# Rounds as hardware loops, and a transpose moved ahead of a split, in a gated graph network on one core

## The chip, the core and the metric

The kernel runs on one core of a Trainium2 chip. The metric is the device time of one execution in microseconds. It took 878.74, 881.6 and 881.85 us in three executions; their median is 881.6.

A core has five engines with a queue of instructions each: TensorE (PE in the profile; its weight loads are shown apart as PEld), VectorE (DVE), ScalarE (ACT), GpSimd (POOL) and SyncE (SP), which only issues DMAs here. They are ordered among each other by semaphores alone.

## The reference

x has 128 graphs of 64 nodes with 256 features, adj is one 64x64 matrix of zeros and ones.

```python
h = relu(layernorm(x))
q, k, v = h @ Wq.T, h @ Wk.T, h @ Wv.T
rel = adj.T * (q @ k.T)                  # per graph
x = x + (rel / norm(rel, axis=2)) @ v
h = relu(layernorm(x)); h_start = h
for _ in range(3):
    a = adj @ h                          # in_mat and out_mat are both adj
    av = concat([a, a])
    z = sigmoid(av @ w3.T + b3 + h @ u3.T + bu3)
    r = sigmoid(av @ w4.T + b4 + h @ u3.T + bu3)
    c = tanh(av @ w5.T + b5 + (r * h) @ u5.T + bu5)
    h = (1 - z) * h + z * c
x = x + h
```

## The kernel before, in words

The 8192 tokens are 16 groups of 512 tokens (eight graphs). Two groups make a pair; there are 8 pairs (PAIRS). The state h of a group is held with its features on the partitions, as two tiles of 128x512 (c = 0, 1). Each fp32 product is made of fp32r parts: a value is split into hi (a copy of ScalarE, rounded) and lo (VectorE's difference, L986), and a product takes three matmuls (`product`, L433 to L435).

One step of one group is a window w, 48 in all. While group X of a pair is in one window, group Y has the next, so that windows alternate between two sets of buffers (s = w % 2). A window on TensorE is: `reset_gate_h` (12 matmuls of u3 into gate), `reset_gate_a` (8 on a_hi, then 4 on a_lo, all L438), `candidate_a` (12 of w5 into cand), `update_gate` (12 of w3 - w4 into gate), `candidate_rh` (12 of u5 on r*h), and `adjacency` (L590, 64 small products with adj, two graphs at a time, which prepare the other group's next window in the PSUM tile fea). ScalarE makes the sigmoids r_s and z_s, the tanh c_s, and hi copies; VectorE makes rh, rh_lo, d_s, and in `update` the new state: product, difference, transpose.

`adjacency` needs the state with tokens on the partitions. VectorE transposes blocks of 32x32 (`turn_half`, L1197, two halves), SP writes h_turned to HBM and reads it back in another order (`turn_state`, L275 and L252), and ScalarE copies h_back to t_s (`take_back`). SP's write waits for both halves of the transpose (h_is_turned).

a_lo is read by PE's last four matmuls of `reset_gate_a` and is written by VectorE's `split_a`, half by half (e = 0, 1), when adjacency and ScalarE's a_hi are done. PE waits there for fea_taken of both halves (L625).

A round is six windows, k = 1, 2, 3, 4, 5 and the next pair's 0. In between, two groups of the next pair go through the attention: normalise, a turn through HBM (`turn_hx`), `queries`, `values` and `scores_by_set` in k = 2 and k = 4, `weighted_sum` at the start of k = 3 and k = 5. The end of a group's three steps is `final` (L1166), which adds the state to the input and lets SP store it; for one of the two groups it stands at the end of the round on VectorE. A start part of its own comes ahead of the first round, and five windows without attention follow the seventh.

The order on each engine is the order of the Python calls. On SP and POOL the rounds are a loop of the hardware (`sp.Fori` L352, `pool.Fori` L413), whose waits are against register values worked out from i. On PE (L754), ScalarE (L975) and VectorE (L1380) they are a Python loop over i, so that all seven rounds are written out as instructions, and each wait has a constant.

Of the kernel before, what the change touches and what calls it, by code (L numbers as in the profile page):

```python
# [32 lines left out]
def gated_graph_kernel(nc, x, adj, adj_t, wq, wk, wv_t, w3_t, b3, u3_t, bu3, w4_t, b4, w5_t, b5,  # L33
# [12 lines left out]
    PAIRS = G // 2  # L46
# [29 lines left out]
    with ctx:  # L76
# [3 lines left out]
        def sem(name):  # L80
            return ctx.enter_context(nc.semaphore(name))
# [103 lines left out]
            sem("m_full"), sem("w_sum"), sem("w_hi_ready"), sem("w_lo_ready"), sem("bias_ready"))  # L185
        tok_full, fea_full, fea_taken = sem("tok_full"), sem("fea_full"), sem("fea_taken")
        tok_taken = sem("tok_taken")
        h_is_turned, h_out, h_in, t_ready = sem("h_is_turned"), sem("h_out"), sem("h_in"), sem("t_ready")
        final_ready = sem("final_ready")
        sq_is_turned, part_ready = sem("sq_is_turned"), sem("part_ready")  # L190
# [21 lines left out]
        h0_out, h0_in, h_lo_new = sem("h0_out"), sem("h0_in"), sem("h_lo_new")  # L212
# [216 lines left out]
        def _(pe):  # L429
# [129 lines left out]
            def weighted_sum(n_v, n_rel):  # L559
                tok_done(n_v)  # L560
                pe.wait_ge(fea_taken, 2 * n_rel + 2)
                for j in range(HQ):
                    for q in (j, j + HQ):
                        for e in range(2):
                            keys = key_half(q, e)
                            last = nc.tensor.matmul(tok[half(e), q, :], S[keys, q, keys], v_s[keys, q, :],
                                                    start=True, stop=True)
                last.then_inc(tok_full, 2)
# [12 lines left out]
            def adjacency(src, n, t_full=None):  # L581
                fea_wait(n, 1)
                for c in range(C):
                    if t_full is not None:
                        pe.wait_ge(t_ready, t_full + c)
                    for q in range(Q):
                        for f in range(2):
                            part = slice(c * P + f * N, c * P + (f + 1) * N)
                            for e in range(2):
                                last = nc.tensor.matmul(set_bank(e)[half(f), c, q, :], src[half(e), q, part],  # L590
                                                        adjT[half(e), half(e)], start=True, stop=True)
                last.then_inc(fea_full, 2)
# [19 lines left out]
            def reset_gate_h(w, s):  # L612
                pe.wait_ge(h_hi_ready, 2 * w + 2)
                for o in range(C):
                    pe.wait_ge(z_ready, 2 * w + (o - 1))
                    linear(gate[:, o, :], "u3", o, h_hi[s], h_lo[s], True, False)

            def reset_gate_a(w, s, n_a):
                pe.wait_ge(a_hi_ready, 2 * w + 2)
                for o in range(C):  # L620
                    for c in range(C):
                        w_hi, w_lo = weight("w4", c, o)
                        one(gate[:, o, :], w_hi, a_hi[s][:, c, :])
                        one(gate[:, o, :], w_lo, a_hi[s][:, c, :])
                pe.wait_ge(fea_taken, 2 * n_a + 2)  # L625
                for o in range(C):
                    for c in range(C):
                        last = one(gate[:, o, :], weight("w4", c, o)[0], a_lo[s][:, c, :], stop=c == C - 1)
                    last.then_inc(r_full, 1)
# [29 lines left out]
            def candidate_rh_last():  # L659
                pe.wait_ge(rh_hi_ready, 2 * LAST)  # L660
                pe.wait_ge(rh_lo_ready, 2 * LAST)
                for e in range(2):
                    for o in range(C):
# [4 lines left out]
                                           (rh_hi[:, c, tokens(e)], rh_lo[:, c, tokens(e)]), False, c == C - 1)  # L668
                        last.then_inc(c_full, 1)

            def window(i, k, use, attention=True, new=True):
                w, s, o = 6 * i + k, k % 2, 1 - k % 2
                if attention and k == 3:
                    weighted_sum(use("v X"), use("rel X"))
                elif attention and k == 5:
                    weighted_sum(use("v Y"), use("rel Y"))
                if k == 0:
                    pe.wait_ge(h_lo_new, 4 * i + 2)
                elif k == 1:
                    pe.wait_ge(h_lo_new, 4 * i + 4)  # L680
                else:
                    pe.wait_ge(h_lo_ready, 8 * i + 2 * (k - 1))
                reset_gate_h(w, s)
                reset_gate_a(w, s, use("adj %d" % (k - 1)) if k > 1 else use_in_round("adj 0" if k else "adj 5", i - 1))
                candidate_a(w, s)
                update_gate(w, s)
                if attention and k == 2:
                    queries(2 * i + 2, use("q X"))
                    values(2 * i + 2, use("v X"))
                    scores_by_set(use("rel X"), use("q X"))  # L690
                elif attention and k == 4:
                    queries(2 * i + 3, use("q Y"))
                    values(2 * i + 3, use("v Y"))
                    scores_by_set(use("rel Y"), use("q Y"))
                if new:
                    candidate_rh(w, s)
                else:
                    candidate_rh_last()
                if k == 5:
                    if new:  # L700
                        pe.wait_ge(h0_plain, 2 * i + 1)
                        adjacency(h0[o], use("adj 5"))
                elif k == 0:
                    pe.wait_ge(h0_plain, 2 * i)
                    adjacency(h0[o], use("adj 0"))
                else:
                    adjacency(t_s, use("adj %d" % k), 8 * i + 2 * k - 1)
# [43 lines left out]
            candidate_rh(0, 0)  # L751
            adjacency(h0[1], n("adj 0"))
            tok_done(n("new 0"))
            for i in range(PAIRS - 1):  # L754
                for k in (1, 2, 3, 4, 5):
                    window(i, k, lambda name: use_in_round(name, i))
                window(i + 1, 0, lambda name: use_in_round(name, i))
            for k in (1, 2, 3, 4):
                window(PAIRS - 1, k, use_in_end, attention=False)
            window(PAIRS - 1, 5, use_in_end, attention=False, new=False)  # L760
# [3 lines left out]
        def _(act):  # L764
# [207 lines left out]
            candidate_tanh(0)  # L972
            split_a(1, 0, n("adj 0"))
            split_a(1, 1, n("adj 0"))
            for i in range(PAIRS - 1):  # L975
                for k in (1, 2, 3, 4, 5):
                    window(i, k, lambda name: use_in_round(name, i))
                window(i + 1, 0, lambda name: use_in_round(name, i))
# [5 lines left out]
        def _(dve):  # L984
# [215 lines left out]
            def update(w, o, s):  # L1200
                new_half(w, o, 0)
                turn_half(w, o, 0)
                new_half(w, o, 1)
                split_a(w, s, 0)
                split_a(w, s, 1)
                turn_half(w, o, 1)


            def reset_state(w, s):
# [167 lines left out]
            kept_part(0, 0)  # L1377
            copy_new_start(1, tokT)
            update(1, 0, 1)
            for i in range(PAIRS - 1):  # L1380
                for k in (1, 2, 3, 4, 5):
                    window(i, k, lambda name: use_in_round(name, i))
                window(i + 1, 0, lambda name: use_in_round(name, i))
                update(6 * i + 7, 0, 1)
                final(2 * i + 1, 1, 6 * i + 6, i)
# [38 lines left out]
```

## Time and profile before

| | |
|---|---|
| three executions, us | 878.74, 881.6, 881.85 |
| the profiled execution, us | 878.74 |
| its span, first to last instruction, us | 877.0 |
| TensorE matmuls busy | 862.6 us, 98% |
| VectorE busy | 740.5 us, 84% |
| ScalarE busy | 492.2 us, 56% |
| GpSimd busy | 122.9 us, 14% |
[...]
| chain that ended last | PE 76%, DVE 9%, issue 6%, DMA 4%, ACT 3% |

The page is of one execution. Busy is the time in which an engine worked on instructions; matmuls overlap, so that one row of 0.39 us for a 128x512 matmul starts 0.23 us after the one before. Gaps that matter are found by comparing starts, or in the chain of waits. "Spare" in the text below is the time from the end of an operation to the start of the one that waits for it.

### The profile page before, as it was taken

How to read it: one execution, taken by the hardware profiler on the slowest of the kernel's cores; microseconds unless marked ns; L12 is line 12 of the kernel's file. 1: busy time of each engine (PE TensorE's matmuls, PEld its weight loads, DVE VectorE, ACT ScalarE, POOL GpSimd, SP SyncE). 2: the span in 40 equal slices, each digit the busy share in tenths (PEclk: the TensorE clock that was granted, in tenths of full speed). 3: DMA queues.
4: the chain of work that ended last, by engine and by line, in shares of the span. 5: the costliest groups of instructions: out<-in, count | busy, mean ns of one | idle time of the engine just before them, and what ended most of it. 6: DMA issues, size and time to landing. Idle time of an engine off the chain costs nothing.

```text
span 877.0 us, 18623 instructions
## 1 busy us (share of the span) xinstructions
PE 862.6 (98%) x7356; PEld 707.4 (81%) x7356; DVE 740.5 (84%) x1518; ACT 492.2 (56%) x881; POOL 122.9 (14%) x161
## 2 busy tenths in 40 slices
PE   8999999999999999999999999999999999999997
PEld 7868888877887888888888888888888777888886
DVE  5988889879889898888988888988889878898666
ACT  5565655646456473665645646556555546555553
POOL 1110112101131020310102101130111201121000
PEclk9999999999999999999999999999999999999999
DMA  6014323533245233551424624155232543234222
GB/s 188 22 51 123 98 96 108 171 108 98 97 137 176 73 121 102 162 169 49 145 73 145 192 65 129 50 175 162 92 102 93 169 124 98 98 112 129 73 73 97
DMA packets 88466, 99.65 MB, mean 114 GB/s; under 512 B 8640, under 2 KB 80576, under 8 KB 88384
## 3 DMA queue, kind: packets, MB, share of 16 engines
q1 hardware_dynamic: 88384, 98.50, 35.4%
q8 instruction: 58, 0.95, 0.4%
q14 instruction: 24, 0.20, 0.1%
HBM read 50.76 MB, written 47.71 MB: 112 GB/s over the span
## 4 chain that ended last, share of the span: by engine, by line
PE 76%; DVE 9%; issue 6%; DMA 4%; ACT 3%; POOL 1%; SPq 1%; DVEq 0%; POOLq 0%
PE gate L438 12%; PE gate L433 9%; PE cand L433 8%; PE cand L435 8%; PE cand L434 8%; PE gate L434 8%; PE gate L435 8%; PE fea L590 5%; PE fea L523 1%; PE tok L433 1%; PE tok L434 1%; PE tok L435 1%; PE fea L435 1%; PE fea L433 1%; PE fea L434 1%
## 5 line engine op out<-in xcount | busy, mean ns | idle before, releaser
L860 ACT ACTIVATE r_s<-gate,b_r 128x512 f32<-128x512 f32 x96 | 60.7, 684 | 93.7 <-PE gate L438 93.7
L766 ACT ACTIVATE h_hi<-h 128x512 fp32r<-128x512 f32 x92 | 57.0, 630 | 62.4 <-DVE h L986 39.7
L766 ACT ACTIVATE rh_hi<-rh 128x512 fp32r<-128x512 f32 x96 | 58.9, 632 | 41.3 <-DVE rh L1212 41.3
L378 POOL TENSOR_TENSOR rstd<-vare,minus_half 128x4 f32<-128x4 f32 x32 | 40.2, 1255 | 294.1 <-DVE vare L1020 294.1
L433 PE MATMUL gate<-h_hi,W_hi_u 128*128 128x512 f32 x192 | 80.1, 417 | 0.2 <-DVE h_lo L986 0.2
L873 ACT ACTIVATE z_s<-gate,b_z 128x512 f32<-128x512 f32 x96 | 62.8, 680 | 28.7 <-PE gate L435 28.7
L1212 DVE TENSOR_TENSOR rh<-r_s,h 128x512 f32<-128x512 f32 x96 | 66.7, 735 | 13.6 <-ACT r_s L860 13.6
L433 PE MATMUL cand<-rh_hi,W_hi_u 128*128 128x512 f32 (+1 forms) x196 | 77.6, 396 | 0.0
L435 PE MATMUL cand<-rh_hi,W_lo_u 128*128 128x512 f32 (+1 forms) x196 | 75.6, 385 | 0.0
L434 PE MATMUL cand<-rh_lo,W_hi_u 128*128 128x512 f32 (+1 forms) x196 | 75.5, 385 | 0.0
L433 PE MATMUL gate<-a_hi,W_hi_wz 128*128 128x512 f32 x192 | 74.8, 390 | 0.6 <-DVE W_lo_wz L986 0.6
L434 PE MATMUL gate<-h_lo,W_hi_u 128*128 128x512 f32 x192 | 75.2, 392 | 0.0
L435 PE MATMUL gate<-h_hi,W_lo_u 128*128 128x512 f32 x192 | 75.1, 391 | 0.0
L433 PE MATMUL cand<-a_hi,W_hi_w 128*128 128x512 f32 x192 | 74.8, 389 | 0.0
L435 PE MATMUL cand<-a_hi,W_lo_w 128*128 128x512 f32 x192 | 74.7, 389 | 0.0
L434 PE MATMUL cand<-a_lo,W_hi_w 128*128 128x512 f32 x192 | 74.7, 389 | 0.0
L438 PE MATMUL gate<-a_hi,W_hi_w 128*128 128x512 f32 x192 | 74.7, 389 | 0.0
L435 PE MATMUL gate<-a_hi,W_lo_wz 128*128 128x512 f32 x192 | 74.7, 389 | 0.0
L438 PE MATMUL gate<-a_hi,W_lo_w 128*128 128x512 f32 x192 | 74.7, 389 | 0.0
L434 PE MATMUL gate<-a_lo,W_hi_wz 128*128 128x512 f32 x192 | 74.7, 389 | 0.0
L1175 DVE SCALAR_TENSOR_TENSOR d_s<-z_s,h 128x512 f32<-128x512 f32 x96 | 62.1, 684 | 11.1 <-ACT z_s L873 11.1
L1180 DVE TENSOR_TENSOR c_s<-z_s,c_s 128x512 f32<-128x512 f32 x94 | 62.7, 668 | 9.3 <-ACT c_s L886 9.3
(154 smaller groups left out, 2035.4 us busy)
## 6 DMA issues: line engine op xcount, KB each, us to landing
h_back<-h_trip SPq DMA_DIRECT2D x216, 128.0 KB, 2.8
h_trip<-h_turned SPq DMA_DIRECT2D x40, 512.0 KB, 2.6
x_s<-x SPq DMA_DIRECT2D x15, 512.0 KB, 5.1
out<-o_s SPq DMA_DIRECT2D x15, 512.0 KB, 3.7
hx_back<-hx_trip SPq DMA_DIRECT2D x56, 128.0 KB, 2.8
h_trip<-h_blk SPq DMA_DIRECT2D x14, 512.0 KB, 3.2
hx_trip<-hx SPq DMA_DIRECT2D x14, 256.0 KB, 3.3
hx_trip<-hx SPq DMA_DIRECT2D x28, 128.0 KB, 3.4
```

The source lines that it names most:

```text
L378: nc.gpsimd.tensor_tensor(rstd[n][:], vare[n][:], minus_half[:], ALU.pow).then_inc(rstd_ready[n], 1)
L433: nc.tensor.matmul(dst, l_hi, r_hi, start=start, stop=False, skip_group_check=True)
L434: nc.tensor.matmul(dst, l_hi, r_lo, start=False, stop=False, skip_group_check=True)
L435: return nc.tensor.matmul(dst, l_lo, r_hi, start=False, stop=stop, skip_group_check=True)
L438: return nc.tensor.matmul(dst, lhs, rhs, start=start, stop=stop, skip_group_check=True)
L590: last = nc.tensor.matmul(set_bank(e)[half(f), c, q, :], src[half(e), q, part], adjT[half(e), half(e)], start=True, stop=True)
L766: return nc.scalar.activation(dst, src, ACT.Copy)
L860: nc.scalar.activation(r_s[:, c, :], gate[:, c, :], ACT.Sigmoid, bias=b_r[:, c:c + 1]).then_inc(r_ready, 1)
L873: nc.scalar.activation(z_s[:, c, :], gate[:, c, :], ACT.Sigmoid, bias=b_z[:, c:c + 1]).then_inc(z_ready, 1)
L1175: nc.vector.scalar_tensor_tensor(d_s[:, c, :], z_s[:, c, :], 1.0, h[s][:, c, :], ALU.subtract, ALU.mult).then_inc(diff_ready, 1)
L1180: nc.vector.tensor_tensor(c_s[:, c, :], z_s[:, c, :], c_s[:, c, :], ALU.mult).then_inc(prod_ready, 1)
L1212: nc.vector.tensor_tensor(rh[:, c, :], r_s[:, c, :], h[s][:, c, :], ALU.mult).then_inc(rh_ready, 1)
```

## The change

- The rounds on PE, ScalarE and VectorE become `Fori` loops of 7 iterations on each of these engines. All waits in them that depend on i are then against register values.
- PE's `reset_gate_h` and `reset_gate_a` of window k=1 move into `first_reset_gate`. It is called once ahead of the loop and then at the end of each iteration, for the next one. The order of PE's matmuls stays the same; the loop's edge now lies between `reset_gate_a` and `candidate_a` of k=1.
- A semaphore sources_seen is raised by PE behind the waits of `weighted_sum` and `adjacency`. Nobody waits for it. The wait ahead of it is then met by an instruction of its own and not by the first weight load.
- In VectorE's `update`, the transpose of half 1 goes ahead of the split of a's half 1. Up to now it was behind it.

```diff
@@ weighted_sum
                 tok_done(n_v)
                 pe.wait_ge(fea_taken, 2 * n_rel + 2)
+                pe.sem_inc(sources_seen, 1)
@@ adjacency
                     if t_full is not None:
                         pe.wait_ge(t_ready, t_full + c)
+                    if c == 0 or t_full is not None:
+                        pe.sem_inc(sources_seen, 1)
@@ tensor engine
+            def first_reset_gate(i):
+                pe.wait_ge(h_lo_new, 4 * i + 4)
+                reset_gate_h(6 * i + 1, 1)
+                reset_gate_a(6 * i + 1, 1, use_in_round("adj 0", i - 1))
@@ window of the tensor engine
                 if k == 0:
                     pe.wait_ge(h_lo_new, 4 * i + 2)
-                elif k == 1:
-                    pe.wait_ge(h_lo_new, 4 * i + 4)
-                else:
+                elif k > 1:
                     pe.wait_ge(h_lo_ready, 8 * i + 2 * (k - 1))
-                reset_gate_h(w, s)
-                reset_gate_a(w, s, use("adj %d" % (k - 1)) if k > 1 else use_in_round("adj 0" if k else "adj 5", i - 1))
+                if k != 1:
+                    reset_gate_h(w, s)
+                    reset_gate_a(w, s, use("adj %d" % (k - 1)) if k else use_in_round("adj 5", i - 1))
                 candidate_a(w, s)
@@ rounds of the tensor engine
-            for i in range(PAIRS - 1):
+            first_reset_gate(0)
+            with pe.Fori(0, PAIRS - 1) as i:
                 for k in (1, 2, 3, 4, 5):
                     window(i, k, lambda name: use_in_round(name, i))
                 window(i + 1, 0, lambda name: use_in_round(name, i))
+                first_reset_gate(i + 1)
@@ rounds of the scalar engine
-            for i in range(PAIRS - 1):
+            with act.Fori(0, PAIRS - 1) as i:
@@ update of the vector engine
                 new_half(w, o, 1)
                 split_a(w, s, 0)
+                turn_half(w, o, 1)
                 split_a(w, s, 1)
-                turn_half(w, o, 1)
@@ rounds of the vector engine
-            for i in range(PAIRS - 1):
+            with dve.Fori(0, PAIRS - 1) as i:
```

## Rows read from the trace of the kernel before

**Rows 1.** The page's part 1: busy time, share, count.

```profile
PE 862.6 (98%) x7356; PEld 707.4 (81%) x7356; DVE 740.5 (84%) x1518; ACT 492.2 (56%) x881; POOL 122.9 (14%) x161
```

**Rows 2.** Busy time by stretch, rounds: length, busy per engine, clock, DMA, GB/s.

```profile
145.05:252.21 107.16, 105.88 (x918) 86.27 (x912) 91.77 (x189) 60.10 (x108) 16.06 (x20) 1.00 0.37 119
...
357.75:462.79 105.04, 105.04 (x918) 86.53 (x913) 91.77 (x189) 60.15 (x108) 15.69 (x20) 1.00 0.39 121
...
673.26:780.86 107.60, 106.23 (x920) 86.20 (x913) 91.79 (x189) 60.05 (x108) 16.06 (x20) 1.00 0.37 118
sum 635.81, PE 633.13 PEld 518.23 DVE 550.87 ACT 360.81 POOL 96.01; mean PE 105.52 PEld 86.37 DVE 91.81 ACT 60.14 POOL 16.00
```

**Rows 3.** Chain of waits, 372 to 388 us: start, us, what.

```profile
375.68 2.72 PE gate L438 x12
...
386.56 1.09 PE fea L590 x64
387.65 0.43 PE gate L433
```

**Rows 4.** Timeline, start of k=1: start us, us, engine, operation.

```profile
375.42 1.28 DVE L986 TENSOR_TENSOR a_lo<-fea,a_hi 128x512 fp32r<-128x512 f32 x2
376.62 0.70 DVE L1197 STREAM_TRANSPOSE h_turned<-h 128x512 f32<-128x512 f32 x1
377.24 1.25 DVE L1166 TENSOR_TENSOR o_s<-h_back,resid 128x512 f32<-128x512 f32 x2
...
377.33 1.07 PE L438 MATMUL gate<-a_lo,W_hi_w 128*128 128x512 f32 x4
...
378.24 0.39 PE L433 MATMUL cand<-a_hi,W_hi_w 128*128 128x512 f32 x1
```

**Rows 5.** Timeline, a_lo in k=2 and in k=4.

```profile
390.45 1.28 DVE L986 TENSOR_TENSOR a_lo<-fea,a_hi 128x512 fp32r<-128x512 f32 x2
...
392.25 0.39 PE L438 MATMUL gate<-a_lo,W_hi_w 128*128 128x512 f32 x1
...
428.10 1.28 DVE L986 TENSOR_TENSOR a_lo<-fea,a_hi 128x512 fp32r<-128x512 f32 x2
...
429.86 0.39 PE L438 MATMUL gate<-a_lo,W_hi_w 128*128 128x512 f32 x1
```

**Rows 6.** Waits, whole run, then 177 to 190: total us, times, longest.

```profile
PEld gate L438 <- DVE a_lo L986: 3.2, 6, 0.7
...
DVE hxT L1034 <- DMA hx_back<-hx_trip: 3.5, 1, 3.5
```

**Rows 7.** Tile rh_lo and line L653, k=1: ns min/median/max, first, last start.

```profile
L986 DVE TENSOR_TENSOR rh_lo<-rh,rh_hi x2: 686/688/689, 382.0 to 382.6; 128x512 fp32r<-128x512 f32 x2
...
L653 PEldq EVENT_SEMAPHORE  x1: 51/51/51, 383.3 to 383.3; - x1
```

**Rows 8.** SP's loop line; the page's DMA parts; landing of tile h_back.

```profile
L352 SPq FUSED_REGOPS  x6: 50/50/64, 64.5 to 592.9; - x6
L352 SPq COMPARE_BRANCH  x6: 40/45/59, 171.4 to 699.5; - x6
...
q8 instruction: 58, 0.95, 0.4%
...
out<-o_s SPq DMA_DIRECT2D x2, 256.0 KB, 2.1
...
DMA to landing us min/median/max: 2.5/2.8/4.2
```

**Rows 9.** Line L1014 near the edge; ScalarE's timeline there.

```profile
L1014 DVEq EVENT_SEMAPHORE  x1: 21/21/21, 375.8 to 375.8; - x1
...
377.99 1.27 ACT L860 ACTIVATE r_s<-gate,b_r 128x512 f32<-128x512 f32 x2 [1.82 <-PE gate L438]
```

**Rows 10.** Line L615 and PE's timeline at the end of adjacency.

```profile
L615 PEldq EVENT_SEMAPHORE  x1: 51/51/51, 372.4 to 372.4; - x1
...
372.67 0.50 PE L433 MATMUL gate<-h_hi,W_hi_u 128*128 128x512 f32 x1
```

More of the change, by code:

```diff
@@ L187, in gated_graph_kernel @@
         tok_taken = sem("tok_taken")
+        sources_seen = sem("sources_seen")
         h_is_turned, h_out, h_in, t_ready = sem("h_is_turned"), sem("h_out"), sem("h_in"), sem("t_ready")
```

## The prediction

> **What bounds the kernel now.** I read the page's busy shares first. TensorE's matmuls fill 98% of the span of 877.0 us, VectorE is at 84%, ScalarE at 56% [rows 1]. As a busy matmul row is no proof of a full array, I went on to stretches of one round each (six windows, w = 6i+1 to 6i+6). The two rounds in the middle take 105.04 us with the PE busy for 105.04 and a granted clock of 1.00; the first takes 107.16, the sixth 107.60, and the six together 635.81 [rows 2]. So 105.04 is the floor of a round, and the six lose only 635.81 - 6 x 105.04 = 5.6 us above it. The chain of waits tells why it is a floor: 12 matmuls of 128x512 follow each other in 2.72 us, 0.227 each, adjacency's 64 small ones take 1.09, and then the next window's first gate matmul is next on the same engine [rows 3]. The chain stays on PE through the whole window. Nothing can be won below the floor by this change, because it leaves every matmul in place; what it can win is some of the 5.6 us, and what it can lose is any new hole in PE's stream.
>
> How near PE is to a hole is seen at the start of window k=1. VectorE writes the second half of a_lo until 375.42 + 1.28 = 376.70, and PE's first matmul on a_lo starts at 377.33: 0.63 us to spare [rows 4]. In k=2 it is 392.25 - 391.73 = 0.52, in k=4 429.86 - 429.38 = 0.48 [rows 5]. In six places of the run it was already too late: 3.2 us in total, ahead of PE's gate loads on a_lo [rows 6].
>
> **Part 1: the second transpose moves ahead of the second split.** In update, VectorE now does a_lo half 0, transpose half 1, a_lo half 1. The transpose occupies 377.24 - 376.62 = 0.62 us of the engine from start to start [rows 4]. So the state's transfer starts 0.6 earlier and a_lo is complete 0.62 later. With a hand-over of about 0.05 (an estimate: the reading in [rows 7] shows it below 0.1) the missing time is 0.62 + 0.05 less the spare: 0.04 in k=1, 0.15 in k=2, 0.24 in k=4; k=3 and k=5 come after weighted_sum and have spare, k=0 as well. That is 0.43 a round, 7 rounds: 3.0. The six places already late pay the full 0.62 instead of some 0.1: 6 x 0.5 = 3.0. Together 6.0. Against it stands what the earlier transfer helps: waits of PE behind a late transfer, as at 177 to 190 us, where VectorE waits 3.5 for hx_back, which queries of k=2 needs [rows 6]; and part 2 gives k=2 time. Bounds: -2 (the transfer is worth most of the late ones) to +7. I take +4.5, nearest to the spare times read in the rows.
>
> **Part 2: three loops instead of written-out rounds.** On PE, ScalarE and VectorE the seven rounds become a loop that jumps back six times. What a jump costs on a queue with little code is seen on SP: the compare-and-branch takes 45 ns [rows 8], and an ALU step of the counter stands ahead of it. That is the lower bound, 0.1 us, hidden wherever work is queued. PE is another matter: it brought in 0.95 MB of instructions in 58 blocks, so some 16 KB each, all along the run [rows 8]; over its 7,356 matmuls and as many loads [rows 1] that is 65 bytes each, so it is their code. A round has 912 weight loads and as many matmuls [rows 2], so 118 KB, seven blocks and more. Where the start of the loop is no longer on the core when PE jumps back, it has to be fetched then, and no row of this trace shows that wait. The nearest rows are transfers: 2.1 us from issue to landing for the smallest groups, 2.8 for h_back, 4.2 the longest of them [rows 8]. I take 2.5, between the two medians.
>
> [...]
>
> [...] ScalarE sits idle for 1.82 ahead of its sigmoid there [rows 9]: nothing.
>
> **Part 3: waits on registers, and sources_seen.** Values of waits are now worked out in registers: some 70 more register instructions a round on PE (an estimate, from about one a wait), 50 ns each for a fused one [rows 8]. They hide while PE's queue is full. It is short only at the end of adjacency: the wait of L615 passes at 372.4, the gate's first matmul starts at 372.67 [rows 10], so 0.2 us to spare against a register step of 0.05 and one event of 0.05 more. The increments of sources_seen are attached to such events. Bounds: 0 to 0.1 x 42 = 4. I take 1.
>
> **Part 4: first_reset_gate.** The same matmuls in the same order, only their place relative to the jump is new: 0.
>
> **Sum.** The profiled execution took 878.74 (span 877.0 and 1.7 around it), the lowest of three; their median is 881.6. 878.7 + 4.5 + 7.7 + 1 = 891.9, so 892. The other two executions are 3 us longer, by late transfers I think, which the holes would partly swallow, so I add nothing.
>
> **Rivals.**
> - The loop's code stays on the core, or is fetched in time: edges cost 0.1 and are hidden. Then 878.7 + 4.5 + 1 = 884.2. For it: PE's blocks arrive early enough now for no hole to show in the middle rounds. Against: the blocks beyond the loop's end are fetched as well before the jump. 0.2.
> - Faster: edges free, and the transfer that starts 0.6 earlier removes the late ones, so that all rounds run at the floor. 878.7 - 5.6 = 873, decided where the spare of a_lo is above 0.67, that is if its start shifts as ScalarE waits less for h_back. Against it: 0.63, 0.52 and 0.48 [rows 4, 5] are all below. 0.08.
> - Dear edges: the fetch queues behind the state's transfers and takes 4.2. Then 6 x 3.6 = 21.6, less 3.7, and 5.5 of the rest: 902. 0.1.
> - The forecast: 0.62.
>
> **How the numbers follow.** Time 892. The range takes in the first rival and reaches to nearly the third: 880 to 900. This kernel's measurement tells about 0.5% from no change, 4.4 us. Slower by more: the forecast nearly whole (0.58) and the dear edges (0.1), 0.68. Same: the first rival and the forecast's low end, 0.24. Faster: 0.08.
>
> **What would show it.** On the changed kernel's chain, a step of "issue" between PE gate L438 and PE cand L433 in k=1, six of them of 1 to 3 us, and none at the end of the seventh round. In its timeline, the matmul on a_lo starting right after VectorE's a_lo in k=1, 2 and 4. Each round near 105.04 + 1.9 + 0.4. If PE runs through from L438 to L433 in 0.23, step 2 is wrong; if a_lo keeps 0.3 or more to spare, part 1 is; if adjacency's end is followed by more than 0.43 in the chain, part 3 costs more than said. A round of 105.04 would make all of it wrong.

## The result, and the profile after

The changed kernel takes 915.0 us, the median of 4 runs (911.2 to 916.0), against 880.2 for the kernel before in the same comparison (878.6 to 881.9). The ratio is 1.039, with an interval of 1.035 to 1.043. The forecast was 892 with a range of 880 to 900. The sign was right, but the loss is three times what was foretold (34.8 against 11.8), and the time lies outside the range. The profiled execution took 917.1.

The page of the changed kernel, its span, its busy shares (part 1), PE's granted clock in 40 slices (part 2), the queues that bring instructions (part 3) and the shares of the chain (part 4):

```profile
span 915.3 us, 19786 instructions
PE 881.5 (96%) x7356; PEld 718.7 (79%) x7356; DVE 750.6 (82%) x1518; ACT 493.4 (54%) x881; POOL 122.3 (13%) x161
PEclk9999999899998999989999899999999999999998
...
q8 instruction: 72, 1.18, 0.5%
q14 instruction: 10, 0.07, 0.0%
...
PE 69%; issue 14%; DVE 10%; ACT 3%; POOL 3%; DMA 1%; DVEq 0%; SPq 0%; POOLq 0%; ACTq 0%
```

Against [rows 1], PE executes the same 7,356 matmuls and is busy for 18.9 us more. Here a busy time that grows with unchanged work points at the clock, and the row PEclk, 9 throughout before, has an 8 in five slices; the mean granted clock fell from 0.998 to 0.979. PE's instruction blocks went from 58 to 72 [rows 8], although the program has become shorter.

The rounds, by the same stretches as [rows 2] (w = 6i+1 to 6i+6; length, busy of each engine, clock, DMA share, GB/s):

```profile
146.49:258.89 112.40, 108.75 (x919) 88.49 (x912) 93.20 (x189) 60.41 (x108) 15.99 (x20) 0.97 0.36 113
258.89:371.37 112.48, 109.09 (x919) 88.58 (x912) 93.25 (x189) 60.32 (x108) 16.00 (x20) 0.97 0.36 113
...
596.66:707.62 110.96, 107.59 (x918) 87.50 (x912) 93.22 (x189) 60.33 (x108) 16.00 (x20) 0.98 0.36 115
707.62:818.98 111.36, 107.70 (x920) 87.64 (x913) 93.26 (x189) 60.38 (x108) 16.00 (x20) 0.98 0.36 114
sum 672.49, PE 651.21 PEld 529.41 DVE 559.35 ACT 362.11 POOL 95.99; mean PE 108.54 PEld 88.23 DVE 93.23 ACT 60.35 POOL 16.00
```

The sum of the six is 672.49 - 635.81 = 36.7 us larger; the span grew by 38.3. So nearly all of the loss lies in these rounds, and every round has its part of it.

PE's timeline at one edge of the loop (start us, us, engine, line, operation, idle time and its releaser). The lines have shifted: the gate's matmuls on a are L439, the candidate's L434 to L436.

```profile
278.65 1.20 PE L439 MATMUL gate<-a_lo,W_hi_w 128*128 128x512 f32 x4
283.01 0.79 PE L434 MATMUL cand<-a_hi,W_hi_w 128*128 128x512 f32 x1 [3.16 <-issue]
283.60 0.63 PE L435 MATMUL cand<-a_lo,W_hi_w 128*128 128x512 f32 x1
284.03 0.63 PE L436 MATMUL cand<-a_hi,W_lo_w 128*128 128x512 f32 x1
...
288.72 0.61 PE L435 MATMUL gate<-a_lo,W_hi_wz 128*128 128x512 f32 x1
289.15 0.41 PE L436 MATMUL gate<-a_hi,W_lo_wz 128*128 128x512 f32 x1
289.40 0.40 PE L434 MATMUL gate<-a_hi,W_hi_wz 128*128 128x512 f32 x1
```

There are two losses here. The first is the hole: the profile shows it as "issue", an engine that waits for nothing recorded. The fourth gate matmul starts at 278.65 + 1.20 - 0.39 = 279.46 (0.39 is what one takes at full clock, starts being 0.227 apart); the next would follow at 279.69 and comes at 283.01, a loss of 3.3. The second stands behind the hole and is easily missed, because no idle time marks it: the matmuls now follow each other in 0.43 us and no longer in 0.227. From 283.01 to 289.15 are 14 steps in 6.14 us, where 14 x 0.227 = 3.18 would do: 2.96 lost. The granted clock of the stretches ahead of it, in it and behind it, and of the stretch behind the fifth hole (length, PE busy, clock, DMA share, GB/s):

```profile
272.40:279.85 7.45, 7.45 (x91) 1.00 0.28 105
282.40:289.20 6.80, 6.19 (x15) 0.50 0.99 289
289.20:296.00 6.80, 6.80 (x90) 1.00 0.33 95
...
620.30:623.70 3.40, 2.89 (x7) 0.50 0.96 277
```

The clock is at 0.50 of full for 6.8 us at the first four holes and for 3.4 at the last two. The low stretch doesn't begin just where PE starts again: here it begins 0.5 to 1.0 us before that at the first five holes, and 1.1 behind it at the last.

What PE's sequencer does in the hole is seen on the loop's own line (engine, operation, count: ns min/median/max, first and last start), which answers to SP's loop line in [rows 8]:

```profile
L763 PEldq FUSED_REGOPS  x7: 68/68/72, 60.2 to 731.7; - x7
L763 PEldq ALU_OP  x7: 32/32/32, 166.1 to 838.6; - x7
L763 PEldq COMPARE_BRANCH  x7: 83/4172/4332, 166.2 to 838.7; - x7
```

Six branches are taken and take some 4.2 us; the seventh isn't taken and takes 0.083. The same operation on VectorE's queue:

```profile
L1390 DVEq COMPARE_BRANCH  x7: 50/56/67, 164.7 to 837.2; - x7
```

ScalarE's takes 40 to 45 ns. A round has 1,906 instructions on PE (1,824 loads and matmuls, the rest register and semaphore instructions), 284 on VectorE and 161 on ScalarE.

The waits (us in total, times, longest), which answer to [rows 6]:

```profile
PE cand L434 <- issue: 19.8, 6, 3.4
...
PEld gate L439 <- DVE a_lo L996: 9.5, 22, 1.3
```

The account, from these rows and from setting each of PE's matmul starts in the six rounds against the same one in a round of 105.04 before: six holes of 3.3 to 3.6, 20.8; the lower clock, four times 2.9 to 3.0 and 1.5 and 1.8, 15.2; a_lo late in k=4 (0.52 a round) and less in k=1 and 0, 4.5; small steps, most of them among the matmuls of weighted_sum, 1.7 (0.3 with PE's rounds written out, so 1.4 goes with PE's loop and its register waits); less the 5.6 that the rounds before had lost to late data. That is 36.6 of 36.7.

### The profile page after: what moved, and what is told of

It reads as the page before. It is cut to its first block, busy times and chain, and to the rows that moved or that the text cites. A ratio compares the mean times of both kernels' runs of the same rounds, so it can differ in the third digit from the quotient of the medians.

```text
span 915.3 us, 19786 instructions
## 1 busy us (share of the span) xinstructions
PE 881.5 (96%) x7356; PEld 718.7 (79%) x7356; DVE 750.6 (82%) x1518; ACT 493.4 (54%) x881; POOL 122.3 (13%) x161
## 4 chain that ended last, share of the span: by engine, by line
PE 69%; issue 14%; DVE 10%; ACT 3%; POOL 3%; DMA 1%; DVEq 0%; SPq 0%; POOLq 0%; ACTq 0%
PE gate L439 10%; PE cand L434 8%; PE gate L434 8%; PE cand L435 7%; PE cand L436 7%; PE gate L435 7%; PE gate L436 7%; PE fea L594 4%; DVE c_s L1190 2%; PE fea L524 2%; POOL rstd L379 2%; PE tok L434 2%; PE tok L435 1%; PE tok L436 1%; PE fea L434 1%
## 5 line engine op out<-in xcount | busy, mean ns | idle before, releaser
L434 PE MATMUL cand<-a_hi,W_hi_w 128*128 128x512 f32 x192 | 80.5, 419 | 19.8 <-issue 19.8
L434 PE MATMUL gate<-h_hi,W_hi_u 128*128 128x512 f32 x192 | 80.3, 418 | 0.3 <-DVE h_lo L996 0.3
L436 PE MATMUL cand<-a_hi,W_lo_w 128*128 128x512 f32 x192 | 79.8, 416 | 0.0
L435 PE MATMUL cand<-a_lo,W_hi_w 128*128 128x512 f32 x192 | 79.8, 415 | 0.0
L434 PE MATMUL cand<-rh_hi,W_hi_u 128*128 128x512 f32 (+1 forms) x196 | 77.3, 394 | 0.0
L434 PE MATMUL gate<-a_hi,W_hi_wz 128*128 128x512 f32 x192 | 75.9, 395 | 0.6 <-DVE W_lo_wz L996 0.6
L896 ACT ACTIVATE c_s<-cand,b_c 128x512 f32<-128x512 f32 x94 | 63.9, 687 | 22.9 <-PE cand L436 21.5
L436 PE MATMUL cand<-rh_hi,W_lo_u 128*128 128x512 f32 (+1 forms) x196 | 75.5, 385 | 0.0
L436 PE MATMUL gate<-h_hi,W_lo_u 128*128 128x512 f32 x192 | 75.3, 392 | 0.0
L436 PE MATMUL gate<-a_hi,W_lo_wz 128*128 128x512 f32 x192 | 74.8, 389 | 0.0
L439 PE MATMUL gate<-a_hi,W_lo_w 128*128 128x512 f32 x192 | 74.7, 389 | 0.0
L439 PE MATMUL gate<-a_hi,W_hi_w 128*128 128x512 f32 x192 | 74.7, 389 | 0.0
```

What stands on the lines that cost most here:

```text
L434: nc.tensor.matmul(dst, l_hi, r_hi, start=start, stop=False, skip_group_check=True)
L435: nc.tensor.matmul(dst, l_hi, r_lo, start=False, stop=False, skip_group_check=True)
L436: return nc.tensor.matmul(dst, l_lo, r_hi, start=False, stop=stop, skip_group_check=True)
L439: return nc.tensor.matmul(dst, lhs, rhs, start=start, stop=stop, skip_group_check=True)
L896: nc.scalar.activation(c_s[:, c, :], cand[:, c, :], ACT.Tanh, bias=b_c[:, c:c + 1]).then_inc(c_ready, 1)
```

## The experiments

**The transpose's new place alone.** The edit to the kernel before:

```diff
                 split_a(w, s, 0)
-                split_a(w, s, 1)
                 turn_half(w, o, 1)
+                split_a(w, s, 1)
```

> The kernel before with one edit: in VectorE's update the transpose of half 1 goes ahead of the split of a's half 1; no loops. Theory A (holes at the loop's edge and the slow clock behind them make the loss, the reorder a few us): a_lo 0.62 later, PE waits about 0.5 in k=4 and 0.1 to 0.3 in k=1 and 2, 5 to 8 places more late than before: 883 to 886 us. Theory B (the earlier transfer gains more than a_lo costs): 875 to 879, rounds at 105.04. Theory C (the reorder is a large part of the 35 us): over 890.

It took 880.6 us (879.8 to 882.8), ratio 0.9995 (0.9984 to 1.0007): nothing, between what theories A and B expected. Its first three rounds show why neither sign won.

```profile
146.52:252.71 106.19, 105.76 (x919) 86.31 (x913) 92.69 (x189) 60.36 (x108) 15.86 (x20) 1.00 0.38 120
252.71:359.18 106.47, 105.75 (x919) 86.30 (x913) 92.70 (x189) 60.35 (x108) 15.87 (x20) 1.00 0.38 120
359.18:465.02 105.84, 105.77 (x918) 86.31 (x913) 92.70 (x189) 60.17 (x108) 15.88 (x20) 1.00 0.38 120
```

The first round gained 1.0 against [rows 2], because its late transfer is gone, and the two rounds that had run at 105.04 lost 0.8 and 0.6 to a_lo. The six add up to 636.5 against 635.8: other late data, mostly the transfer that queries waits for, cost 3.4 less than before, and a_lo 4.1 more (5.8 against 1.8).

**PE's rounds written out, all else as changed.** The edit to the changed kernel:

```diff
-            with pe.Fori(0, PAIRS - 1) as i:
+            for i in range(PAIRS - 1):
```

> The changed kernel with PE's rounds written out again, ScalarE and VectorE still loops, order of update as changed, sources_seen kept. Theory A: nothing but the reorder is left, 882 to 887 us, the clock at 1.00 in every round, no hole between gate L439 and cand. Theory D (the waits on registers of ScalarE and VectorE, or their edges, cost a good part): 893 to 905, with VectorE's rh later in k=1.

884.2 us (883.7 to 885.9), ratio 1.0035 (1.0023 to 1.0046). So 31 of the 35 us hang on PE's loop, with the new order in update. The clock is at its full level in all of the rounds, and they add up to 639.3. What is left over the run before it, 3.6 us, belongs to the loops of VectorE and ScalarE, sources_seen and first_reset_gate together. The waits for a_lo show where it arises (us in total, times, longest):

```profile
PEld gate L439 <- DVE a_lo L996: 14.1, 25, 1.4
PE gate L439 <- DVE a_lo L996: 4.6, 14, 0.9
```

PE itself idled for 4.6 us on a_lo, against 0.7 before. Which of the small edits makes a_lo later by these tenths isn't told apart.

**The edge moved behind update_gate.** The edit to the changed kernel:

```diff
                 reset_gate_a(6 * i + 1, 1, use_in_round("adj 0", i - 1))
+                candidate_a(6 * i + 1, 1)
+                update_gate(6 * i + 1, 1)
...
-                candidate_a(w, s)
-                update_gate(w, s)
+                if k != 1:
+                    candidate_a(w, s)
+                    update_gate(w, s)
```

> The changed kernel with PE's loop edge behind update_gate of k=1: candidate_a and update_gate of k=1 move to the end of the iteration, same order of matmuls. The last wait ahead of the edge is then met some 2 us early, so PE's queue should be full. Theory A: the branch still takes about 4.1 us, but 3 to 4 us of matmuls lie queued behind it, the hole shrinks from 3.6 to below 1 us, the clock stays at 1.00, 884 to 890 us. Rival (the branch waits until the engine has run dry, or the queue holds little): holes of 3 us and more and the slow clock as before, 910 us and more.

892.2 us (890.4 to 898.2), ratio 1.013 (1.008 to 1.018), 2 us above what was expected. The branch is as long as ever, median 4.16 us, but 17 matmuls start while it lasts, against 4 at the first and 3 at the other five edges of the changed kernel. What comes through is small and comes in two places (waits, as above):

```profile
PE fea L594 <- issue: 6.4, 6, 1.4
...
PE cand L434 <- issue: 2.2, 6, 0.6
```

The hole in adjacency lies 4.6 us behind the first, and in the trace the second block after the branch moves 6.0 to 6.9 us after it. So here PE stayed behind beyond the first block. And in the rounds the clock never fell, with holes of at most 1.4 us. The branch also tells something of what it collides with: here the 512 KB write of the state was issued 3.1 to 3.2 us ahead of it and had landed 0.5 us ahead of it, but the first two of h_back's reads of 128 KB were issued 0.5 to 0.6 and 0.1 to 0.2 us ahead, and PE's block began to move 1.7 to 2.0 us after the branch.

**A hole of the same length without any loop.** The kernel before, with PE held back in k=1 of rounds 2 to 7 until rh is written, which candidate_a doesn't need:

```diff
+                if k == 1 and attention and i > 0:
+                    pe.wait_ge(rh_ready, 2 * w + 2)
                 candidate_a(w, s)
```

> The kernel before, written out, without any loop on PE, and one wait more: in k=1 of rounds 2 to 7 PE waits for VectorE's rh before candidate_a, which makes a hole of some 3.3 us at the place of the loop's edge. Theory A (a hole alone lets the clock fall to 1.2 GHz for some us behind it): six holes of 3.3 and 1.5 to 3 us each for the clock, 905 to 918 us, granted clock 0.97 to 0.98 in those rounds. Rival (the clock falls for another reason, as the fetch or the branch): clock 1.00 in all rounds, 897 to 901 us.

One execution: 908.8 us. The wait, and the stretches ahead of the second hole and from inside it on:

```profile
PE cand L433 <- DVE rh L1214: 21.1, 6, 3.7
```

```profile
270.00:276.90 6.90, 6.71 (x79) 1.00 0.11 36
278.80:285.60 6.80, 4.93 (x12) 0.50 0.75 220
285.60:292.00 6.40, 6.40 (x69) 1.00 0.58 175
```

There is no branch in PE's rounds here, its blocks are 58 as before, and the clock falls to 0.50 for 3.4 us at three holes and for 6.8 at the other three (the expectation's figure in GHz is the author's: the profile gives the clock as a share). So the fall needs no jump; here it goes with PE's hole. At this hole 1.9 us of the 6.8 lie before PE starts again, and cost nothing. The rounds add up to 666.1, and the account closes: the holes are 3.4 to 3.9, 22.1 in all, the clock costs 1.6 to 1.7 three times and 2.4 to 2.8 three times, 12.8 in all, a_lo 0.9, less 5.6 of late data, 30.2 against 666.1 - 635.8 = 30.3.

**A third of that hole.** The same edit with r_ready in place of rh_ready:

```diff
+                if k == 1 and attention and i > 0:
+                    pe.wait_ge(r_ready, 2 * w + 2)
                 candidate_a(w, s)
```

> The kernel before, written out, with one wait more in k=1 of rounds 2 to 7: PE waits for ScalarE's r before candidate_a, a hole of 1.0 to 1.3 us. With the 3.3 us holes of the run before, this tells whether a short hole also lets the clock fall. If the clock falls only behind a long one: 6 x 1.1, 885 to 889 us, clock 1.00. If any hole does it: 6 x (1.1 + 1.5 to 2.9), 895 us and more.

One execution: 881.9 us, 3 us below what was expected. The wait, and one round with its clock:

```profile
PE cand L433 <- ACT r_s L862: 5.4, 6, 0.9
```

```profile
251.62:358.18 106.56, 105.64 (x918) 86.36 (x912) 91.93 (x189) 59.94 (x108) 16.08 (x20) 1.00 0.38 119
```

The clock doesn't fall. The six rounds add up to 639.0, 3.2 more than before, where the holes, 1.06 from start to start beyond the usual step, are 6.4: most of the late data vanished in them, as the forecast had said of its own holes.

**The old order of update put back, loops kept.** The edit to the changed kernel:

```diff
                 split_a(w, s, 0)
-                turn_half(w, o, 1)
                 split_a(w, s, 1)
+                turn_half(w, o, 1)
```

> The changed kernel with VectorE's update in the order of before; all loops stay. Theory A: the places ahead of the edge and in k=4 where PE waits for a_lo go (0.5 in k=4, 0.1 to 0.3 in k=0 and 1), 3 to 6 us less: 909 to 912 us. If the reorder gains by the earlier transfer: 916 or more. The branch is then reached with more queued (a_lo is met earlier), so holes of 3.0 to 3.4 and not 3.6.

899.9 us (898.5 to 905.5), ratio 1.024 (1.020 to 1.028), some 10 us below what was expected. The order that is worth nothing by itself is worth 15 us when PE loops. The loop's line and PE's timeline at the second edge:

```profile
L763 PEldq COMPARE_BRANCH  x7: 83/3537/4037, 165.6 to 820.9; - x7
```

```profile
274.03 1.09 PE L439 MATMUL gate<-a_lo,W_hi_w 128*128 128x512 f32 x4
277.58 0.49 PE L434 MATMUL cand<-a_hi,W_hi_w 128*128 128x512 f32 x1 [2.46 <-issue]
```

The branch is shorter by 0.6 at the median, and a_lo is no longer late. In the changed kernel the 512 KB write of the state (h_trip) was issued 0.70 us ahead of the branch, at 278.05 against 278.75, and PE's 16 KB block began to move 1.65 to 1.9 us after the branch. With the old order the write is issued at 274.4, 0.49 behind the branch, and the block moves 1.0 after it. The transfer pays instead: h_trip lands after 3.5 to 4.2 us at the six edges, against 2.6 before. The clock falls for 3.4 us only, and at four edges of six; the rounds add up to 655.4, 17.1 less than changed: 4.2 from the holes (16.6, of 2.5 to 3.1), 8.2 from the clock, 4.4 from a_lo.

**PE's loop alone.** As the last, and the loops of ScalarE and VectorE written out as well:

```diff
-            with act.Fori(0, PAIRS - 1) as i:
+            for i in range(PAIRS - 1):
...
-            with dve.Fori(0, PAIRS - 1) as i:
+            for i in range(PAIRS - 1):
```

> PE's loop alone, with first_reset_gate and sources_seen; ScalarE and VectorE written out, VectorE's update in the order of before. Theory A: all that the loops cost is in PE's edge, so this is as slow as the changed kernel with the order put back: 897 to 902 us. If the register waits and edges of ScalarE and VectorE cost some us of their own: 892 to 896.

901.5 us (899.3 to 904.9), ratio 1.026 (1.023 to 1.029). Holes of 1.9 to 3.1 and a low clock at four edges of six: it can't be told apart from the last. The two other loops cost nothing that shows beside PE's holes.

**How long may a body be?** The kernel before, with eight small loops of three passes ahead of the rounds on PE, each of the form

```diff
+            with pe.Fori(0, 3):
+                for _ in range(420):
+                    nc.tensor.matmul(cand[:, 0, 0:16], ident[:], ident[:, 0:16], start=True, stop=True)
```

> The kernel before with eight loops of three iterations ahead of its work on PE, bodies of 50, 115, 180, 240, 350, 420, 470 and 560 small matmuls, four instructions each, so 200 to 2240 instructions; they are extra work, and the total time says nothing. Two taken branches each. If a loop stays on the core up to some size, branches of small bodies take 0.05 to 0.1 us and those of large ones 4. Theory A: short up to about 1000 to 1800 instructions, 4 us at 1880 and 2240 (a round has 1850 and the register instructions). Rival: every taken branch on PE costs 4 us, whatever the body.

The branches of the bodies with 1,680, 1,880 and 2,240 instructions (the kernel's own time means nothing here):

```profile
L728 PEldq COMPARE_BRANCH  x3: 76/207/208, 1375.1 to 1733.5; - x3
...
L731 PEldq COMPARE_BRANCH  x3: 79/3536/3697, 1934.1 to 2335.2; - x3
...
L734 PEldq COMPARE_BRANCH  x3: 76/3340/3348, 2574.1 to 3052.0; - x3
```

Up to 1,680 instructions a taken branch takes 0.21 to 0.24 us, as in all shorter bodies down to 200; at 1,880 it takes 3.5 to 3.7. The limit lies between, with each loop where it stands in the program; whether a body's place in the 16 KB blocks shifts it was not tried. The granted clock was 0.50 in these loops, from 20 to 3000 us, with PE busy all the time; that their branches would be as long at full clock is not shown. The round has 1,906, so it is over by 26 to 226. With no other transfer under way the branch costs 3.3 to 3.7, so of the 4.2 in the changed kernel 0.5 to 0.9 is for what it collides with, an estimate from these differences.

**The edge announced.** The edit to the changed kernel asks for a hint for the back edge of PE's loop alone; the trace shows it as an instruction of 36 ns at the head of the body (BRANCH_PREFETCH_HINT below):

```diff
-            with pe.Fori(0, PAIRS - 1) as i:
+            with pe.bass.Fori(0, PAIRS - 1, engines=HINTED, hint_back_edge=True) as i:
```

> [...] If the 4.1 us of the branch are the fetch of the loop's first instructions (theory A), the branch gets short (below 1 us), the hole and the slow clock go, and 884 to 888 us are left. If the branch waits for something else (the engine to run dry, the registers), it stays at 4 us and the kernel at 913 to 917.

884.6 us (883.0 to 888.0), ratio 1.005 (1.004 to 1.007): 30 of the 35 us come back by one instruction of 36 ns a round.

```profile
L765 PEldq BRANCH_PREFETCH_HINT  x7: 36/36/45, 60.2 to 704.0; - x7
...
L765 PEldq COMPARE_BRANCH  x7: 88/449/4106, 166.3 to 810.1; - x7
```

Five branches take 0.44 to 0.49 us. One takes 4.1, and only there is the clock low, for 3.4 us; its round is 111.2 long, the others 106.3 to 106.6. An instruction block began to move 2.2 to 3.1 us ahead of each of the five short branches, and none in the 5 us ahead of the long one. What a block holds the trace doesn't tell: in the changed kernel one moved 2.1 to 3.8 us ahead of three of the long branches too. That the hint has the loop's start fetched ahead is therefore the author's reading; measured is the branch, 0.44 to 0.49 us in five of six against some 4.2 in all six. This profiled execution is the slowest of seven: at 888.0 it is 5 us above the fastest, about what the long round costs, so the fastest may have had no long branch; only this one was traced.

**The edge announced, with the old order.** Both edits above together.

> Three loops, PE's with the hint, and the order of before in update. Theory A: nothing of the loss is left but an edge of 0.45 us that lies under queued matmuls: 879 to 882 us. If register waits and events cost by themselves, what is above 882 is theirs.

892.5 us (891.6 to 893.8), ratio 1.014 (1.012 to 1.017), outside what was expected. The hint works (0.44 to 0.49 in five, 3.0 in one), and yet it is 8 us slower than with the new order. The waits name the larger part of it, of the whole run:

```profile
DVE hxT L1046 <- DMA hx_back<-hx_trip: 19.2, 7, 4.1
...
PE fea L436 <- DVE hxT_lo L998: 5.1, 5, 1.8
```

In the old order the state's write is issued 0.33 to 0.50 us behind the branch, lands after 3.4 to 4.5 us, and the chain from hx_back to queries comes late. Where the holes were long, hxT's wait for hx_back was 5.6 us in total and little of it reached PE; with short holes it shows. Here the transpose's early place does help, by the way that the prediction had named and priced too low.

**A body under the limit.** The edit to the changed kernel leaves out half of adjacency's matmuls in k=1 to 4, so the body has 1,650 instructions:

```diff
-                    for q in range(Q):
+                    for q in range(Q if t_full is None else Q // 2):
```

> The changed kernel, order of update as changed, no hint, but adjacency of windows k = 1 to 4 leaves out half of its groups (q = 2 and 3), in the rounds and at the end. PE's loop body falls from 1906 instructions to 1650, below the 1680 at which a loop of the size test still stayed on the core; the work on PE falls by 0.5 us a window, 32 windows: 17 us. Theory A (the edge is dear because the body is too long): branch 0.2 us, no hole, clock 1.00, 885 - 17 = 866 to 871 us. Rival (the size test's loops are not like this one): branch 4 us, 915 - 17 = 895 to 900 us.

881.4 us, the median of eight (877.8 to 889.3), ratio 1.003 (0.9998 to 1.006); two more, outside this median, took 892.7 and 904.2. The forecast of 866 to 871 was missed, though the branch came out as it said. The branch, and PE's instruction blocks on the page, 72 in the changed kernel:

```profile
L763 PEldq COMPARE_BRANCH  x7: 76/212/4071, 165.5 to 806.2; - x7
...
q8 instruction: 22, 0.36, 0.2%
```

Five of six branches take 0.21 to 0.24, one 4.07. The branch is cheap again with the kernel's own code and transfers around it, and between the block at 147.9 us and that at 374.3 none moves: in that time PE passes two edges (165.5 and 271.7) without a block. That the kernel is not faster than before, with PE's work shorter, has its reason in the wait for a_lo, which became PE's limit:

```profile
PE gate L439 <- DVE a_lo L996: 12.6, 20, 1.2
```

The one long branch is open. It appears in both hinted kernels too, one of six each time, at no fixed round. In this trace a block moved 3.2 us ahead of the long branch and none ahead of the five short ones, and nine blocks moved from there on, up to 470 us, then none until 808; what set off that first block no run tells. The ten executions have the lower mean clock the longer they are (0.998 at 877.8, 0.987 at 904.2), as more long branches in some of them would give; one alone was traced.

**The transpose early only where it helps.** The kernel before, with the new order in k=0, 3 and 5 alone, where a_lo has spare:

```diff
+            def update(w, o, s, late=True):
...
-                split_a(w, s, 1)
+                if late:
+                    split_a(w, s, 1)
                 turn_half(w, o, 1)
+                if not late:
+                    split_a(w, s, 1)
...
-                    update(w, o, s)
+                    update(w, o, s, late=k not in (0, 3, 5))
```

> The kernel before, written out, with the transpose ahead of the split only where a_lo has spare (windows k = 0, 3 and 5). Theory: it keeps what the earlier transfer gains and pays no wait for a_lo; at most 0.3% is in it: 877 to 880 us. Rival: the late transfers are those of k=1 and k=4, which keep their order, so the same as before.

879.7 us (877.1 to 882.1) against 879.9, ratio 0.9999 (0.998 to 1.002). Nothing is won. No version beat the kernel before.

## Why the prediction was wrong, step by step

**What bounds the kernel: right.** PE's stream was the limit in each run with the full work, and holes in it came out in the time. That nothing is won below the floor held too: no kernel with all of its work was faster than before by more than its interval.

**Part 2, the edge: the place and the reason were right, the size was too small, and one cost was missing.** The chain shows the "issue" step between the gate and the candidate in k=1, six of them and none at the seventh edge, as foretold. That the loop's start isn't on the core any more is what the body sizes point to (0.21 us at 1,680 instructions, 3.5 to 3.7 at 1,880), and the short body with its 22 blocks against 72. The first failing term is "I take 2.5" for the fetch. The branch takes 3.3 to 3.7 with no other transfer about, 3.5 with the old order and 4.2 with the new. The landing of a small transfer, from which 2.5 came, was a poor likeness: in the changed kernel the block's own movement is only 0.9 to 1.15 us, it begins 1.65 to 1.9 us after the branch, and the branch ends 1.3 to 1.5 us after the block has landed. The cover, 0.6 in the prediction, rested on an estimated 0.3 for reaching the branch; at the edge shown above the branch starts 0.10 behind the first matmul on a_lo (278.75 against 278.65), and at all six the last matmul ahead of the hole starts 0.70 behind the branch. That a branch is covered by matmuls passed on ahead of it shows in the edge moved: 17 start during its 4.06 to 4.36 us, and the hole there is at most 0.6. With a cover of 0.7 the hole is 3.5 and not 1.9: 20.8 and not 11.4.

The larger error is a term that the sum didn't have. At each hole of over 3 us the clock was at 0.50 for 3.4 or 6.8 us, which cost 15.2 us in all. The two holes added on purpose, one of 3.4 to 3.9 us and one of 1.06, show that it comes with the longer hole without any loop, and not with the shorter. Nothing in the rows of before could give that price for a hole in mid-round, but its trace could have raised the question what happens to the clock when PE stops. In its last 7 us, where PE is busy for 1.75, the mean clock is 0.69:

```profile
870.00:877.00 7.00, 1.75 (x8) 0.69 0.44 150
```

With the hole as forecast, 1.9, the term may or may not have arisen: in PE's loop alone, one hole of 2.0 was followed by the low clock and one of 1.9 was not.

The term "less 3.7 absorbed" was right in kind. Of the 5.6 us before, 1.8 were a_lo's, and of the other 3.8, 2.7 of them ahead of queries, nothing is left in the changed kernel's rounds. a_lo's new 4.5 is counted apart.

**The rival of dear edges** was the nearest. It had the branch (4.2) and nearly the hole (3.6 against 3.5), and its reason in part: a block that moves while the state's transfer is under way goes with 0.5 to 0.9 of the 4.2. It gave 902, and the missing 13 are the clock. It had a chance of 0.1, and the range ended below it, at 900, although the fetch had no row of its own and 4.2 was its upper bound. A range that reached to it would still have left the time 13 outside.

**The rival of code that stays** was missed by 26 to 226 instructions: the body under the limit has a 0.21 us branch in five edges of six. What stood against it, blocks from beyond the loop's end, agrees with the count: in the changed kernel 9 or 10 blocks begin to move from one taken branch to the next, where the body fills 7.5 (1,906 instructions at some 65 bytes).

**Part 1, the transpose: wrong in its sum, and its effect lay elsewhere.** By itself it costs 0, not 4.5. a_lo is late in k=4 by 0.3 and in k=2 by 0.1, near the 0.24 and 0.15 of the sum, but in k=1 by 0.1 to 1.0 against 0.04. (The sum's own 0.24 is a slip: 0.62 + 0.05 - 0.48 is 0.19, which takes 0.3 off the 3.0.) The late transfers that it removes pay for nearly all of it; the bound of -2 had been set from those and the value taken near the other end. In the loop it costs 15, and that step was not in the sum: it puts 512 KB 0.70 us ahead of the branch and makes a_lo, the last wait ahead of the branch, later. The prediction saw the second of these and gave it no price at the edge.

**Part 3, registers:** 1 was forecast, and PE's loop shows 1.4, the small steps among weighted_sum's matmuls. With PE written out the small edits together cost 3.6 (part 4 is in it, not told apart), inside the rounds all of it as a later a_lo. With the edge announced, 884.6 against 884.2, nothing more of the loop's register waits shows in the time.

**VectorE's and ScalarE's edges** cost nothing, as said, but not for the reason given. Nothing had to be hidden: with bodies of 284 and 161 instructions their branches take 50 to 67 and 40 to 45 ns.

**The sum** was +13.2 on the profiled execution of before. The changed rounds gave: a_lo and registers +6.2 (forecast 5.5), edges +20.8 less 5.6 (forecast 7.7), clock +15.2 (forecast 0). That the first of these came out near is partly luck: the forecast had a_lo late in other places, and alone the transpose costs nothing.

## What to carry to other kernels

Before rounds become a loop, count the instructions of the body on each engine: here a branch took 0.05 to 0.07 us with 284 on VectorE, 0.21 with 1,680 on PE and 4.2 with 1,906, and with a hint at the body's head 0.44 to 0.49 at five edges of six. Price a hole in PE's stream with what comes behind it: each of 3 us and more here drew 1.5 to 3.0 more at half the clock, those of 1.4 and less inside the rounds drew none. And look at what is sent just ahead of the edge: with the state's write issued 0.70 us ahead of the branch PE's block began 1.65 to 1.9 us after it, with the write 0.49 behind 1.0. And two edits that are free apart need not be so together: the transpose's new place, ratio 0.9995 by itself, cost 15 us beside the loop (915.0 against 899.9).

## What the runs showed of the hardware that was not expected

- A taken branch on PE takes 0.21 to 0.24 us with bodies of 200 to 1,680 instructions, and 3.3 to 3.7 with 1,880 and 2,240 (no other transfers); not taken, 0.08. With a hint, 0.44 to 0.49 at five edges of six.
- With the hint or with a short body, one edge of six in the traced execution still took 3.0 to 4.1. With the hint no instruction block had moved in the 5 us ahead of it, as one had ahead of each short one; with the short body one had, as at no other edge. No run tells why.
- At all 16 holes of 3.0 to 3.9 us in PE's busy stream in k=1 the granted clock was 0.50 for 3.4 or 6.8 us, never for another time. The low stretch began between 1.9 us before PE started again and 1.1 behind it. At 11 of 1.9 to 2.8 in k=1 it was so 6 times, without an order by length (2.03 yes, 2.82 no), and at those of 1.1 to 1.4 in the rounds never.
- Instruction blocks and data that moved together were both late: with a 512 KB write issued 0.70 us ahead of the branch, or two reads of 128 KB some 0.5 and 0.15 us ahead, the block moved 1.65 to 2.0 us after the branch and the branch took some 4.2; with the write issued 0.49 behind, 1.0 and some 3.5. That write then landed after 3.5 to 4.2 us, and not after 2.6.
- With the edge moved, PE had a second hole of up to 1.4 us, 4.6 us behind the first at the second edge; the second block moved 6.0 to 6.9 us after the branch.
